# Attention scores with one head per 32 partitions and a causal mask added by TensorE, in an 8-core attention and expert block

## The chip, the cores and the metric

The kernel runs on 8 NeuronCores of one Trainium2 chip, with no communication between them. Each core takes 2 of the 16 sequences. The metric is the device time in microseconds of the slowest core.

## The reference

For x of shape (16, 512, 128) the block returns x + attention(xn) + experts(xn), where xn is the layer norm of x over 128 features.

- Attention has 16 heads of 8 features. `scores = q·k / sqrt(8) + slope(head) * (key - query)`, a causal mask sets every score with key > query to minus infinity, then softmax over keys, weights times v, and an output projection. q, k, v have biases.
- The experts: 32 routed experts with 64 hidden units each, of which each token takes 8 (chosen within 2 of 4 groups) with normalised sigmoid weights, and one shared expert. Each is `silu(x Wg) * (x Wu)` times Wd.

All is in float32. The kernel keeps the precision by splitting an operand into a part rounded to the format fp32r and the rest.

## The kernel before

A core handles B = 2 sequences of S = 512 tokens, as 4 tiles of 128. The five engines run instruction streams written out by hand, which meet at semaphores.

**Expert stage.** A unit is one pair of experts (or the shared expert): `project_unit` (lines 967 to 992) makes a gate and an up product of 128 hidden rows by 512 tokens, each as `three_passes` (lines 938 to 941) of fp32r matmuls. ScalarE applies silu (`gate`, line 471), VectorE multiplies (`hide`, line 741), GpSimd multiplies by the routing weights (`weigh`, line 384), and `down` (line 1006) adds the unit's output into `sums_ps` with a plain fp32 matmul, which the profile counts as two. There are 34 units; `schedule()` places two downs beside each unit from unit 16 on. The projections to q, k and v, and the first maxima, stand between the units.

**Attention stage.** 16 heads by 2 sequences make NG = 8 groups of 4 heads, n = 0 to 7. The features of a group lie on 120 to 128 partitions of `kq_rows`: three blocks of 32 rows (high k by high q, low k by high q, high k by low q), then rows for the row maxima, for the position term, and four rows of steps that mask blocks above the diagonal coarsely. SyncE's DMAs (`fill_rows`, line 318) put them there, and GpSimd's DMA brings the fixed rows. So that one matmul gives the products of 4 heads, `set_apart` and `q_set_apart` write 4 copies of the rows, each zeroed outside its own head's rows (lines 410, 493, 570 and 763; on GpSimd, ScalarE and VectorE).

For each group:

1. `maxima` (line 1035): 10 matmuls of a query tile by a key tile for 4 heads, 128x512 each, two to a use of two PSUM banks. In the 4 on the diagonal `mask_diagonal` (line 1024) adds a 128x512 product of identity and mask. VectorE reduces each use over keys (`maximum`, lines 784 and 786).
2. `split_maxima` and `turn_maxima` (line 1046): the maxima, in two parts, are transposed, ScalarE moves them into rows of q (`move_maxima`, line 485), and `q_set_apart` makes the 4 copies of q.
3. `scores` (line 1056): 10 matmuls of 128x512 with key tile on the partitions, so that the maximum is subtracted in the product. ScalarE takes the exponential of each (line 562). GpSimd's `clear_diagonal` (line 434) sets what is above the diagonal to 0 in the 4 diagonal blocks; in the last group `mask_diagonal` does that instead.
4. `multiply` (line 1083): values times weights for a key tile, 4 matmuls whose outputs are 32 partitions each (column tiles of the array), two passes each.
5. `turn_sums` (line 935), then `divide` on VectorE.

The order of TensorE's work is written out at lines 1175 to 1230: while group n is scored, the maxima of n + 1 and the first of n + 2 are made between. A bank is reused when `score_free` or `max_free` says so. The line at the centre of both products is:

```python
last = pe.matmul(out.rearrange("p (j q) -> p j q", j=PER), k_rows[n % GROUPS][rows, tile(kb)], q_apart[n % 2][rows, :, tile(qb)], start=True, stop=not whole)
```

## Time and profile before

| What | Value |
|---|---|
| Median of 3 runs | 198.2 us (198.13 to 198.58) |
| Profiled execution, its own time | 196.72 us |
| Its span, slowest core | 195.0 us |
| TensorE busy | 176.7 us (91% of the span) |
| VectorE busy | 128.7 us (66%) |
| GpSimd busy | 111.6 us (57%) |
| ScalarE busy | 103.5 us (53%) |

The rows below are of the profiled execution on its slowest core. The span runs from the first to the last instruction; 1.7 us of the execution's own time lie around it. PE is TensorE's matmuls, PEld its weight loads, DVE is VectorE, ACT ScalarE, POOL GpSimd, SPq the queue of SyncE's DMAs. A matmul's recorded duration includes the time in which its last results leave the array, so neighbours overlap: the distance between starts tells the rate.

### The profile page before, as it was taken

To read this page: it belongs to the slowest core of one execution; us is meant where nothing else is said; L and a number is where in the kernel's file an instruction comes from. 1 tells how busy PE (TensorE), PEld (TensorE's weight loads), DVE (VectorE), ACT (ScalarE), POOL (GpSimd) and SP (SyncE) were. 2 spreads that over 40 slices of the span, in tenths; PEclk is the share of its full clock that TensorE was granted. 3 is DMA by queue.
4 is the path that set the end of the run, shared out by engine and by line. 5 is a ranking of instruction groups with operands and counts; after the bars stand their busy time and mean duration, and the time that the engine had idled before them with its cause. 6 is when DMAs were issued, how large, how long until landed. Compare 5 with 4: busy or idle time off the path is not lost.

```text
span 195.0 us, 2726 instructions; the slowest of 8 cores (192.7 to 195.0 us)
## 1 busy us (share of the span) xinstructions
PE 176.7 (91%) x872; PEld 107.8 (55%) x872; DVE 128.7 (66%) x263; ACT 103.5 (53%) x203; POOL 111.6 (57%) x117
## 2 busy tenths in 40 slices
PE   5795878997999979999999999999998999998993
PEld 2274545864775646666666554646464557462442
DVE  1439999998533385354585299798888887885202
ACT  2385434563123241312355358787877876877860
POOL 3649411028942999972556717869695949534200
PEclk9998799999999999999999999999999999999999
DMA  4899500079989257992000003031301201000001
GB/s 116 213 300 219 169 2 0 30 208 235 235 201 241 69 174 197 211 219 62 0 0 3 0 0 73 10 63 21 74 6 37 49 0 54 5 0 0 0 3 54
DMA packets 11750, 17.32 MB, mean 89 GB/s; under 512 B 1976, under 2 KB 5432, under 8 KB 11576
## 3 DMA queue, kind: packets, MB, share of 16 engines
q1 hardware_dynamic: 11688, 16.63, 34.5%
q0 software_dynamic: 48, 0.52, 1.2%
q8 instruction: 7, 0.11, 0.2%
q14 instruction: 7, 0.06, 0.1%
HBM read 13.35 MB, written 0.66 MB: 72 GB/s over the span
## 4 chain that ended last, share of the span: by engine, by line
PE 63%; DVE 19%; ACT 7%; issue 4%; DMA 3%; SPq 2%; DVEq 0%; ACTq 0%
PE sums_ps L1006 14%; PE score_pair L1056 10%; DVE gate_up L763 7%; PE sums_ps L1083 6%; PE quad L1035 5%; PE quad L939 5%; PE quad L941 5%; PE quad L940 5%; ACT kq_rows L485 3%; DMA raw<-in_wu 3%; PE quad L1024 3%; PE misc_ps L935 2%; ACT hidden L562 2%; DVE hidden L741 2%; PE score_pair L1035 1%
## 5 line engine op out<-in xcount | busy, mean ns | idle before, releaser
L562 ACT ACTIVATE hidden<-score_pair 128x512 f32<-128x512 f32 x76 | 43.7, 597 | 18.8 <-PE score_pair L1056 16.6
L384 POOL TENSOR_TENSOR hidden<-hidden,raw 128x512 f32<-128x512 f32 x32 | 40.9, 1304 | 13.1 <-DVE hidden L741 10.6
L471 ACT ACTIVATE hidden<-quad 128x512 f32<-128x512 f32 x34 | 20.4, 600 | 50.5 <-PE quad L941 50.4
L741 DVE TENSOR_TENSOR hidden<-quad,hidden 128x512 f32<-128x512 f32 x34 | 23.3, 689 | 27.2 <-PE quad L941 23.9
L939 PE MATMUL quad<-xt_hi,gate_up 128*128 128x512 f32 x66 | 34.4, 521 | 6.0 <-DVE hidden L741 6.0
L786 DVE TENSOR_REDUCE parts<-quad 128x4 f32<-128x1024 f32 x28 | 33.9, 1222 | 8.0 <-PE quad L1035 7.7
L410 POOL TENSOR_TENSOR gate_up<-kq_rows,const 128x512 fp32r<-128x512 f32 x31 | 33.5, 1097 | 3.2 <-ACT kq_rows L485 3.2
L1056 PE MATMUL score_pair<-gate_up,kq_rows 120*128 120x512 f32 (+1 forms) x76 | 31.9, 452 | 3.0 <-DVE gate_up L763 2.7
L1006 PE MATMUL sums_ps<-hidden,wd 128*128 128x512 f32 x68 | 32.8, 592 | 0.0
L434 POOL TENSOR_SCALAR_AFFINE_SELECT hidden<-hidden 128x512 f32<-128x512 f32 x28 | 17.8, 634 | 21.7 <-ACT hidden L562 21.7
L941 PE MATMUL quad<-xt_lo,gate_up 128*128 128x512 f32 x66 | 26.6, 403 | 0.0
L940 PE MATMUL quad<-xt_hi,gate_up 128*128 128x512 f32 x66 | 26.5, 402 | 0.0
L1035 PE MATMUL quad<-gate_up,kq_rows 120*128 120x512 f32 x70 | 23.9, 409 | 0.1
L1056 PEld LDWEIGHTS score_pair<-gate_up,kq_rows 120*128 120x128 f32 (+1 forms) x76 | 13.9, 190 | 16.4 <-ACT hidden L562 6.8
L1083 PE MATMUL sums_ps<-hidden,values 128*32 128x256 f32 (+3 forms) x240 | 21.4, 437 | 0.4 <-ACT hidden L562 0.4
L763 DVE TENSOR_SCALAR gate_up<-kq_rows,const 128x512 fp32r<-128x512 f32 x22 | 19.5, 927 | 2.9 <-ACT kq_rows L485 2.5
L939 PEld LDWEIGHTS quad<-xt_hi,gate_up 128*128 128x128 f32 x66 | 12.7, 193 | 15.5 <-DVE hidden L741 9.3
L1006 PEld LDWEIGHTS sums_ps<-hidden,wd 128*128 128x128 f32 x68 | 12.6, 189 | 7.5 <-issue 4.9
L940 PEld LDWEIGHTS quad<-xt_hi,gate_up 128*128 128x128 f32 x66 | 12.8, 194 | 5.8 <-issue 4.1
L1035 PEld LDWEIGHTS quad<-gate_up,kq_rows 120*128 120x128 f32 x70 | 13.2, 190 | 3.3 <-issue 1.0
L374 POOL TENSOR_TENSOR gate_up<-raw,gate_up 128x512 fp32r<-128x512 f32 (+2 forms) x10 | 10.9, 1114 | 6.4 <-ACT gate_up L450 6.4
L941 PEld LDWEIGHTS quad<-xt_lo,gate_up 128*128 128x128 f32 x66 | 12.7, 192 | 3.0
(138 smaller groups left out, 200.7 us busy)
## 6 DMA issues: line engine op xcount, KB each, us to landing
raw<-wt_rows SPq DMA_DIRECT2D x32, 256.0 KB, 5.0
kq_rows<-kq_split SPq DMA_DIRECT2D x24, 128.0 KB, 3.1
wd<-in_wd SPq DMA_DIRECT2D x1, 1088.0 KB, 12.9
raw<-in_wg SPq DMA_DIRECT2D x3, 256.0 KB, 6.7
raw<-in_wu SPq DMA_DIRECT2D x3, 256.0 KB, 7.9
x_rows<-in_x SPq DMA_DIRECT2D x2, 256.0 KB, 4.8
kq_rows<-in_fixed POOLq DMA_DIRECT2D x1, 512.0 KB, 10.8
out<-result SPq DMA_DIRECT2D x1, 256.0 KB, 2.3
```

What stands on the lines that cost most here:

```text
L384: pool.tensor_tensor(slot, slot, spread[:, c % SPREAD_RING, r % CHUNK, :], ALU.mult).then_inc(weighted, 1)
L410: pool.tensor_tensor(out[n % 2][:, j, :], rows[n % GROUPS].bitcast(F32), mask, ALU.mult).then_inc(done, 1)
L562: act.activation(weights[:, kb, :, qb * P:(qb + 1) * P], bank("score", n, p).rearrange("p (j q) -> p j q", j=PER), ACT.Exp).then_inc(score ...
L763: V.tensor_scalar(out[n % 2][:, j, :], rows[n % GROUPS].bitcast(F32), const[:, own + j:own + j + 1], None, ALU.mult).then_inc(done, 1)
L786: V.tensor_reduce(out[:, (4, 5, 3, None, 2)[r], :], ps.rearrange("p i (j k) -> p j i k", j=PER), AX.XY, ALU.max, negate=True).then_inc(don ...
L939: pe.matmul(out, lhs[0], rhs[0], start=True, stop=False)
L940: pe.matmul(out, lhs[1], rhs[0], start=False, stop=False)
L941: return pe.matmul(out, lhs[0], rhs[1], start=False, stop=True)
L1006: pe.matmul(ffn_ps[:, :], wd[:, tile(u)], hidden[:, k % HIDDEN_RING, :], start=u == 0, stop=u == UNITS - 1).then_inc(summed, 1)
L1035: last = pe.matmul(out.rearrange("p (j k) -> p j k", j=PER), q_rows[g][0:ROWS, tile(qb)], k_apart[n % 2][0:ROWS, :, tile(kb)], start=True, ...
L1056: last = pe.matmul(out.rearrange("p (j q) -> p j q", j=PER), k_rows[n % GROUPS][rows, tile(kb)], q_apart[n % 2][rows, :, tile(qb)], start= ...
L1083: last = pe.matmul(out[32 * j:32 * j + 32, (first - start) * P:(end - start) * P], values[:, b, at:at + 32], weights[:, kb, j, first * P:e ...
```

## The change

Each head of a group gets 32 partitions of its own: 24 rows of high and low products, 2 for the maxima and 6 for positions. No zeroed copies are then needed, as a matmul contracts the 32 rows of one head only (`head_rows`). The rows are put there by TensorE: `spread_rows` multiplies 32 rows of the projections by fixed 0/1 matrices, 6 matmuls of 128x512 for two groups, and ScalarE moves two banks at a time (`move_rows`). `fill_rows`, `set_apart`, `q_set_apart`, `split_qk`, `clear_diagonal` and `mask_diagonal` are gone.

`maxima` and `scores` now go by 6 uses each: a row of tiles (three kinds of width: 512 columns; 384 and another 128; 256) for two heads, in two banks. After the products of the two heads every diagonal block gets the mask by a matmul of 128 columns over all 128 rows (identity by mask), in every group. `turn_maxima` makes the whole shifted q of the group in PSUM (one matmul of 512 columns, 4 of 128), and ScalarE moves it (`move_shifted`). Scores and maxima share three pairs of banks in turn. Weights are held twice, so exponentials wait for the multiply of two groups ago. GpSimd begins `weigh` only when 15 units are hidden, and has nothing after the expert stage. VectorE takes the low parts of k and q from PSUM (`split_kq`). In the listing `pair(...)` is the two banks of a use.

```diff
+MAXIMA = [(3, 0), (3, 1), (2, 0), (2, 1), (1, 0), (1, 1)]
+SCORES = [(0, 0), (0, 1), (1, 0), (1, 1), (2, 0), (2, 1)]
...
+kq_rows = held("kq_rows", [P, 2, NG, S], F32R)
+q_shifted = held("q_shifted", [P, 2, S], F32R)
...
 score_pair = outer.enter_context(nc.psum_tensor("score_pair", [P, 2, S], F32))
-score_ps = [score_pair[:, n, :] for n in range(2)]
+pairs = [quad[:, 0:2, :], quad[:, 2:4, :], score_pair[:, :, :]]
...
-SPLIT_ATTENTION_AT, QK_AT, VALUES_AT, ROWS_AT = 10, ((12, 13), (19, 21)), (17, 18), (12, 13, 15, 18)
-K_APART_AT, MAXIMA_AT, MAX_TURN_AT, Q_APART_AT = ((21, 22, 22, 22), (25, 29, 33, 31)), (23, 24, 25, 27, 28), 30, (31, 31, 30, 31)
...
+SPLIT_ATTENTION_AT = 8
...
+BESIDE = [(9, ("kq", 0, 0)), (11, ("spread", 0, 0, 0)), (12, ("spread", 0, 0, 1)), (13, ("kq", 0, 1)), (15, ("spread", 0, 1, 0)), (16, ("spread", 0, 1, 1)), (17, ("values", 0))]
+BESIDE += [(18, ("kq", 1, 0)), (20, ("spread", 1, 0, 0)), (21, ("spread", 1, 0, 1)), (22, ("kq", 1, 1)), (24, ("spread", 1, 1, 0)), (25, ("spread", 1, 1, 1)), (26, ("values", 1))]
+BESIDE += [(27 + i, ("max", 0, i)) for i in range(6)]
+TURN_AT = 33
+AHEAD = 4
...
+USES = [(2, use) for _, use in BESIDE]
+slots = [("max", 1, i) for i in range(AHEAD)]
+for n in range(NG - 1):
+    for i in range(NS):
+        slots.append(("score", n, i))
+        if i < NM - AHEAD:
+            slots.append(("max", n + 1, i + AHEAD))
+        elif n + 2 < NG:
+            slots.append(("max", n + 2, i - (NM - AHEAD)))
+USES += [((i + 1) % 3, use) for i, use in enumerate(slots)]
+USES += [((2, 1)[i % 2], ("score", NG - 1, i)) for i in range(NS)]
...
-    def fill_rows(n):
...
...
-        pool.wait_ge(hidden_full, k + 1)
+        pool.wait_ge(hidden_full, max(k + 1, LAG))
...
-    def split_qk(n):
...
-        pool.tensor_tensor(kq_split[:, LO_OF[n % 2], :].bitcast(F32R), qk_full[:, :], kq_split[:, HI_OF[n % 2], :], ALU.subtract).then_inc(qk_lo_full, 1)
...
-    def set_apart(n, js, rows, own, out, done):
...
-            pool.tensor_tensor(out[n % 2][:, j, :], rows[n % GROUPS].bitcast(F32), mask, ALU.mult).then_inc(done, 1)
...
-    def clear_diagonal(n, kb):
...
...
+    def move_shifted(n):
+        act.wait_ge(misc_full, MISC_READY["q", n])
+        act.copy(q_shifted[:, n % 2, :], misc_ps[:, :]).then_inc(misc_free, 1)
...
+    def move_rows(b, w, half):
+        g = b * GROUPS + 2 * half
+        act.wait_ge(pair_full, FULL_AT["spread", b, w, half])
+        act.copy(kq_rows[:, w, g:g + 2, :], pair("spread", b, w, half)).then_inc(act_free, 1)
...
+    def exponentials(n, i):
+        kb, h = SCORES[i]
+        if n == 0:
+            act.wait_ge(summed, ALL_UNITS - HIDDEN_RING + -(-2 * (h + 1) * COLUMNS // S))
+        elif n == 1:
+            act.wait_ge(summed, ALL_UNITS)
+        else:
+            act.wait_ge(multiplied, (n - 1) * TILES)
+        act.wait_ge(pair_full, FULL_AT["score", n, i])
+        width = (S, S, 2 * P)[kb]
+        act.activation(weights[n % 2][:, 2 * h:2 * h + 2, SEGMENT[kb]:SEGMENT[kb] + width], pair("score", n, i)[:, :, 0:width], ACT.Exp).then_inc(act_free, 1)
...
+    def split_kq(b, w):
...
+        V.scalar_tensor_tensor(kq_lo[:, :], pair("kq", b, w)[:, 0, :], (bk, bq)[w][:, 0:1], kq_hi[:, :].bitcast(F32), ALU.add, ALU.subtract).then_inc(dve_free, 1)
...
+    def maximum(n, i):
+        qb, h = MAXIMA[i]
+        dve.wait_ge(pair_full, FULL_AT["max", n, i])
+        if n:
+            dve.wait_ge(max_split, n)
+        ps = pair("max", n, i)
+        last = V.tensor_reduce(max_rows[:, qb, 2 * h:2 * h + 2], ps[:, :, 0:(qb + 1) * P], AX.X, ALU.max, negate=True)
+        if qb == 2:
+            last = V.tensor_reduce(max_rows[:, 0, 2 * h:2 * h + 2], ps[:, :, 3 * P:], AX.X, ALU.max, negate=True)
+        last.then_inc(dve_free, 1)
...
+    def take_pair(*use):
...
+        assert planned == use, (planned, use)
+        before = last_on.get(p)
+        if before in ACT_FREE:
+            pe.wait_ge(act_free, ACT_FREE[before])
+        elif before:
+            pe.wait_ge(dve_free, DVE_FREE[before])
...
+    def spread_rows(b, w, half):
+        if (b, w, half) == (0, 0, 0):
+            pe.wait_ge(fixed_in, 16)
+        out = take_pair("spread", b, w, half)
+        pe.wait_ge(dve_free, DVE_FREE["kq", b, w])
+        parts = [(F_SPREAD + 2 * w * P, kq_hi), (F_SPREAD + (2 * w + 1) * P, kq_lo), (F_FIXED + w * P, fixed[:, F_ROWS:])]
+        for r, (at, source) in enumerate(parts):
+            for i in range(2):
+                rows = slice((2 * half + i) * BLOCK, (2 * half + i + 1) * BLOCK)
+                last = pe.matmul(out[:, i, :], fixed[rows, at:at + P], source[rows, :], start=r == 0, stop=r == len(parts) - 1)
+        last.then_inc(pair_full, 1)
...
-    def mask_diagonal(out, which):
-        return pe.matmul(out.rearrange("p (j c) -> p j c", j=PER), ident_r[:, :], masks[:, which, :].unsqueeze(1).to_broadcast([P, PER, P]), start=False, stop=True)
...
-    def maxima(n, r):
...
-            last = pe.matmul(out.rearrange("p (j k) -> p j k", j=PER), q_rows[g][0:ROWS, tile(qb)], k_apart[n % 2][0:ROWS, :, tile(kb)], start=True, stop=qb != kb)
-            if qb == kb:
-                last = mask_diagonal(out, 0)
-            if n == 0:
-                last.then_inc(score_full, 1)
...
+    def head_rows(j):
+        return slice(32 * j, 32 * j + 32)
+    def maxima(n, i):
+        qb, h = MAXIMA[i]
+        out = take_pair("max", n, i)
+        if i == 0 and n in (0, GROUPS):
+            pe.wait_ge(act_free, ACT_FREE["spread", n // GROUPS, 1, 1])
+        blocks = [(qb, 0)] + ([(0, 3 * P)] if qb == 2 else [])
+        for block, (t, at) in enumerate(blocks):
+            for j in range(2):
+                rows = head_rows(2 * h + j)
+                pe.matmul(out[:, j, at:at + (t + 1) * P], kq_rows[rows, 1, n, tile(t)], kq_rows[rows, 0, n, 0:(t + 1) * P], start=block == 0, stop=False)
+        for t, at in blocks:
+            for j in range(2):
+                last = pe.matmul(out[:, j, at + t * P:at + (t + 1) * P], fixed[:, F_IDENT:F_IDENT + P], fixed[:, F_MASK:F_MASK + P], start=False, stop=(t, at) == blocks[-1])
+        last.then_inc(pair_full, 1)
...
-        take_misc("max", n)
-        pe.transpose(misc_ps[:, 0:P], max_cols[:, :, :].rearrange("p t r -> p (t r)"), ident).then_inc(misc_full, 1)
...
-    def scores(n, p):
...
-        last = pe.matmul(out.rearrange("p (j q) -> p j q", j=PER), k_rows[n % GROUPS][rows, tile(kb)], q_apart[n % 2][rows, :, tile(qb)], start=True, stop=not whole)
-        if whole:
-            last = mask_diagonal(out, 1)
-        last.then_inc(score_full, 1)
...
+        take_misc("q", n)
+        ident_r = fixed[:, F_IDENT:F_IDENT + P]
+        pe.matmul(misc_ps[:, :], ident_r, kq_rows[:, 1, n, :], start=True, stop=False)
+        for i in range(TILES):
+            last = pe.matmul(misc_ps[:, tile(i)], max_cols[:, i, :], ident_r, start=False, stop=i == TILES - 1)
+        last.then_inc(misc_full, 1)
...
+    def scores(n, i):
+        kb, h = SCORES[i]
+        out = take_pair("score", n, i)
+        if i == 0:
+            pe.wait_ge(misc_free, MISC_FREE["q", n])
+        blocks = [(kb, 0)] + ([(3, 3 * P)] if kb == 1 else [])
+        for block, (t, at) in enumerate(blocks):
+            for j in range(2):
+                rows = head_rows(2 * h + j)
+                pe.matmul(out[:, j, at:at + S - t * P], kq_rows[rows, 0, n, tile(t)], q_shifted[rows, n % 2, t * P:], start=block == 0, stop=False)
+        for t, at in blocks:
+            for j in range(2):
+                last = pe.matmul(out[:, j, at:at + P], fixed[:, F_IDENT:F_IDENT + P], fixed[:, F_LOWER:F_LOWER + P], start=False, stop=(t, at) == blocks[-1])
+        last.then_inc(pair_full, 1)
...
     def multiply(n, kb):
...
-        pe.wait_ge(score_free, bank_use["score", n, 0] + SCORED[kb])
-        if n < NG - 1:
-            pe.wait_ge(masked, n * TILES + kb + 1)
+        pe.wait_ge(act_free, ACT_FREE["score", n, {0: 1, 1: 3, 3: 3, 2: 5}[kb]])
...
-                last = pe.matmul(out[32 * j:32 * j + 32, (first - start) * P:(end - start) * P], values[:, b, at:at + 32], weights[:, kb, j, first * P:end * P],
-                                 start=kb == 0, stop=kb == end - 1)
+                column = SEGMENT[kb] - kb * P
+                last = pe.matmul(out[32 * j:32 * j + 32, (first - start) * P:(end - start) * P], values[:, b, at:at + 32], weights[n % 2][:, j, column + first * P:column + end * P],
+                                 start=kb == 0, stop=kb == (2 if end == TILES else end - 1))
```

On TensorE, in the attention stage, while group 1 is scored. Before, from the last multiply of group 0 (score_pair gets scores, quad maxima, masks come by L1024, L1083 multiplies):

```order
L1083 MATMUL sums_ps<-hidden,values 32x128 x4
L1056 MATMUL score_pair<-gate_up,kq_rows 128x512
L1035 MATMUL quad<-gate_up,kq_rows 128x512
L1024 MATMUL quad<-masks,ident_r 128x512
L1035 MATMUL quad<-gate_up,kq_rows 128x512
L1024 MATMUL quad<-masks,ident_r 128x512
L1056 MATMUL score_pair<-gate_up,kq_rows 128x512 x2
L1035 MATMUL quad<-gate_up,kq_rows 128x512 x2
L1024 MATMUL quad<-masks,ident_r 128x512
L935 MATMUL misc_ps<-const,sums_t 128x128 x4
```

The same place in the changed program (L947 scores with mask L950, L923 maxima with mask L926, L975 multiplies, L933 and L935 the shifted q):

```order
L975 MATMUL sums_ps<-hidden,values 32x256 x4
L947 MATMUL quad<-q_shifted,kq_rows 128x512 x2
L950 MATMUL quad<-fixed 128x128 x2
L923 MATMUL score_pair<-kq_rows 128x256 x2
L926 MATMUL score_pair<-fixed 128x128 x2
L947 MATMUL quad<-q_shifted,kq_rows 128x384 x2
L947 MATMUL quad<-q_shifted,kq_rows 128x128 x2
L950 MATMUL quad<-fixed 128x128 x4
L923 MATMUL quad<-kq_rows 128x512 x2
L926 MATMUL quad<-fixed 128x128 x2
L933 MATMUL misc_ps<-kq_rows,fixed 128x512
L935 MATMUL misc_ps<-fixed,max_cols 128x128 x4
```

Where 24 matmuls of 512 columns made the scores and maxima of a group, 64 narrower ones do now: 32 over the rows of one head, 32 of 128 columns over all rows, and the two kinds alternate 12 times a group.

On TensorE, in the expert stage, at unit 12. Before, the logits stood between a unit and the projection to k:

```order
L954 MATMUL misc_ps<-gate_w,xt_raw 128x32 x4
L939 MATMUL score_pair<-xt_hi,wqk_hi 128x512
L940 MATMUL score_pair<-xt_hi,wqk_lo 128x512
L941 MATMUL score_pair<-xt_lo,wqk_hi 128x512
```

In the changed program the projection to k has moved to unit 9, and the spreading of its rows follows the logits:

```order
L833 MATMUL misc_ps<-gate_w,xt_raw 128x32 x4
L902 MATMUL score_pair<-kq_hi,fixed 128x512 x2
L902 MATMUL score_pair<-kq_lo,fixed 128x512 x2
L902 MATMUL score_pair<-fixed 128x512 x2
L818 MATMUL quad<-xt_hi,gate_up 128x512
```

Six matmuls are inserted at each of the units 11, 12, 15, 16, 20, 21, 24 and 25; they took the place of DMAs.

## Rows read from the trace of the kernel before

**Rows 1.** The page: busy us (share of span) xinstructions; the last chain's shares by engine.

```profile
PE 176.7 (91%) x872; PEld 107.8 (55%) x872; DVE 128.7 (66%) x263; ACT 103.5 (53%) x203; POOL 111.6 (57%) x117
...
PE 63%; DVE 19%; ACT 7%; issue 4%; DMA 3%; SPq 2%; DVEq 0%; ACTq 0%
```

**Rows 2.** Busy time by stretch: expert stage, then the attention rounds of groups 1 and 2.

```profile
60.00:80.00 20.00, 18.63 (x64) 11.42 (x63) 10.70 (x15) 6.06 (x11) 16.24 (x13) 1.00 0.68 168
80.00:95.00 15.00, 15.00 (x56) 9.99 (x55) 7.56 (x11) 3.84 (x7) 9.27 (x8) 1.00 0.55 135
...
121.40:131.30 9.90, 9.46 (x64) 5.35 (x63) 8.41 (x13) 7.72 (x17) 7.76 (x10) 1.00 0.19 39
131.30:141.20 9.90, 9.46 (x62) 5.38 (x61) 8.39 (x13) 7.71 (x17) 7.73 (x10) 1.00 0.23 50
```

**Rows 3.** The chain that ended last, one round on: start us, us, what.

```profile
120.23 0.50 PE score_pair L1056
...
130.16 0.50 PE score_pair L1056
```

**Rows 4.** Waits of TensorE: us in total, times, longest.

```profile
PE score_pair L1056 <- DVE gate_up L763: 2.7, 6, 0.5
...
PE score_pair L1035 <- DVE gate_up L763: 1.4, 1, 1.4
```

**Rows 5.** Timeline of TensorE, matmuls (PE) and weight loads (PEld): start us, us.

```profile
120.23 0.19 PEld L1056 LDWEIGHTS score_pair<-gate_up,kq_rows 128*128 128x128 f32 x1 [0.92 <-DVE gate_up L763]
120.34 0.42 PEld L1035 LDWEIGHTS quad<-gate_up,kq_rows 120*128 120x128 f32 x2
...
121.03 0.40 PE L1056 MATMUL score_pair<-gate_up,kq_rows 120*128 120x512 f32 x1
121.36 0.16 PEld L1083 LDWEIGHTS sums_ps<-hidden,values 128*32 128x32 f32 x8 [0.37 <-issue]
121.36 0.42 PE L1083 MATMUL sums_ps<-hidden,values 128*32 128x128 f32 x8
121.72 0.19 PEld L1056 LDWEIGHTS score_pair<-gate_up,kq_rows 120*128 120x128 f32 x1 [0.20 <-issue]
121.72 0.50 PE L1056 MATMUL score_pair<-gate_up,kq_rows 120*128 120x512 f32 x1
122.06 0.40 PE L1035 MATMUL quad<-gate_up,kq_rows 120*128 120x512 f32 x1
122.06 0.19 PEld L1024 LDWEIGHTS quad<-masks,ident_r 128*128 128x128 f32 x1
122.29 0.39 PE L1024 MATMUL quad<-masks,ident_r 128*128 128x512 f32 x1
```

**Rows 6.** Groups of instructions by shape, 120 to 180 us: count, busy us, mean ns, idle before.

```profile
L1083 PE MATMUL sums_ps<-hidden,values 128*32 128x512 f32 x48 | 6.4, 605 | 0.0
L1083 PE MATMUL sums_ps<-hidden,values 128*32 128x384 f32 x48 | 5.1, 498 | 0.0
...
L1083 PE MATMUL sums_ps<-hidden,values 128*32 128x128 f32 x48 | 2.6, 285 | 0.0
```

**Rows 7.** Timeline of TensorE in the round of group 2.

```profile
126.94 0.27 PE L1046 MATMUL misc_ps<-const,max_cols 128*128 128x128 f32 x1
```

**Rows 8.** Timeline of TensorE around the output projection: plain fp32, 128 columns.

```profile
160.28 1.16 PE L1101 MATMUL misc_ps<-wo,heads_t 128*128 128x128 f32 x8
161.20 0.48 PE L1056 MATMUL score_pair<-gate_up,kq_rows 128*128 128x512 f32 x1
```

**Rows 9.** Timeline of TensorE in the expert stage at units 14 and 15.

```profile
44.99 0.50 PE L939 MATMUL quad<-xt_hi,gate_up 128*128 128x512 f32 x1 [1.56 <-DVE hidden L741]
```

**Rows 10.** The costliest groups of the page on the other engines.

```profile
L562 ACT ACTIVATE hidden<-score_pair 128x512 f32<-128x512 f32 x76 | 43.7, 597 | 18.8 <-PE score_pair L1056 16.6
L384 POOL TENSOR_TENSOR hidden<-hidden,raw 128x512 f32<-128x512 f32 x32 | 40.9, 1304 | 13.1 <-DVE hidden L741 10.6
...
L786 DVE TENSOR_REDUCE parts<-quad 128x4 f32<-128x1024 f32 x28 | 33.9, 1222 | 8.0 <-PE quad L1035 7.7
L410 POOL TENSOR_TENSOR gate_up<-kq_rows,const 128x512 fp32r<-128x512 f32 x31 | 33.5, 1097 | 3.2 <-ACT kq_rows L485 3.2
...
L434 POOL TENSOR_SCALAR_AFFINE_SELECT hidden<-hidden 128x512 f32<-128x512 f32 x28 | 17.8, 634 | 21.7 <-ACT hidden L562 21.7
```

More of the change, by code:

```diff
@@ L248, in program @@
+        PAIR_OF = {use: p for p, use in USES}
+        FULL_AT = {use: n + 1 for n, (_, use) in enumerate(USES)}
+        BY_ACT = [use for _, use in USES if use[0] in ("spread", "score")]
+        BY_DVE = [use for _, use in USES if use[0] not in ("spread", "score")]
+        ACT_FREE, DVE_FREE = {u: n + 1 for n, u in enumerate(BY_ACT)}, {u: n + 1 for n, u in enumerate(BY_DVE)}
+        misc_use = {u: n for n, u in enumerate(MISC)}
         MISC_READY = {u: n + 1 for u, n in misc_use.items()}
@@ L250, in program, with pair @@
         MISC_FREE = {u: n + 1 for n, u in enumerate(u for u in MISC if u[0] != "xt")}
-        BANK_READY = {u: n + 1 for u, n in bank_use.items()}
-        def bank(*use):
-            if use[:2] == ("score", NG - 1):
-                return (score_ps + [quad[:, 2, :], quad[:, 3, :]])[use[2] % 4]
-            return score_ps[bank_use[use] % 2]
+        def pair(*use):
+            return pairs[PAIR_OF[use]]
         HALF = TILES // 2
@@ L524, in _ @@
                 gate(k)
-                for b in range(B):
-                    for w in range(2):
-                        if k == QK_AT[b][w] + 1:
-                            round_qk(2 * b + w)
+                for at, use in BESIDE:
+                    if k == at and use[0] == "kq":
+                        round_kq(*use[1:])
+                    if k == at and use[0] == "spread":
+                        move_rows(*use[1:])
                 if k == XT1:
@@ L609, in _ @@
             move_sums(n - 1)
-            for p in range(2, 9):
-                exponentials(n, p)
+            for i in range(2, NS):
+                exponentials(n, i)
             half_moves(0)
-            exponentials(n, 9)
             half_moves(1)
@@ L851, in _ @@
             for k, weighing in STEPS:
-                for b in range(B):
-                    if k == VALUES_AT[b] + 1:
-                        move_values(b)
                 if UNITS + DOWN_LAG in weighing:
@@ L1259, in fixed_rows @@
-    return rows
+    f = np.zeros((P, F_END), np.float32)
+    p = np.arange(P)
+    f[:, F_IDENT:F_IDENT + P] = np.eye(P)
+    f[:, F_MASK:F_MASK + P] = np.where(p[None, :] > p[:, None], -1e30, 0)
+    f[:, F_LOWER:F_LOWER + P] = np.where(p[:, None] > p[None, :], -1e30, 0)
+    spread, given = f[:, F_SPREAD:F_FIXED].reshape(P, 4, P), f[:, F_FIXED:F_ROWS].reshape(P, 2, P)
+    for part, copies in enumerate(((0, 2), (1,), (0, 1), (2,))):
+        for i in range(P):
+            head, d = i % BLOCK // DH, i % DH
+            for r in copies:
+                spread[i, part, 32 * head + r * DH + d] = 1
@@ new lines, in fixed_rows @@
+    for g in range(GROUPS):
+        ones, positions = g * BLOCK, g * BLOCK + 1
+        f[ones, F_ROWS:], f[positions, F_ROWS:] = 1, np.arange(S)
+        for j in range(PER):
+            head, at = g * PER + j, 32 * j + R_ALIBI
+            k, q = given[:, 0, at - 2:at + 4], given[:, 1, at:at + 4]
+            k[ones, 0:2] = 1
+            k[positions, 2:4] = 1
+            k[ones, 4], k[ones, 5] = -high[head], -low[head]
+            q[ones, 0], q[ones, 1] = high[head], low[head]
+            q[positions, 2:4] = 1
@@ L1262, in constants @@
+    return f
 def constants():
     c = np.zeros((P, C_END), np.float32)
[L1265 removed]
     c[:, C_IDENT:C_IDENT + P] = np.eye(P)
[L1267 to L1273 removed]
```

455 lines of the change are left out of this document (129 added, 326 removed).

## The prediction

> **What bounds the kernel now.** I read the page's busy shares first: TensorE is busy for 91% of the span, and 63% of the chain that ended last is its matmuls [rows 1]. The table by stretch says where: in the expert stage from 60 to 95 us PE is busy all the time or nearly, and in an attention round it works 9.46 of 9.90 us, while VectorE has 8.4, ScalarE 7.7 and GpSimd 7.8 of it [rows 2]. The chain returns to the first score matmul of a group every 130.16 − 120.23 = 9.93 us [rows 3]; so one round is 9.9 us, and seven follow each other. In a round the one wait is TensorE's for VectorE's copies of q, 2.7 us in 6 rounds; in the expert stage there is one of 1.4 us for the copies of k [rows 4]. What GpSimd does ends nothing directly. So the change must be priced on TensorE: it takes work from the engines that TensorE seldom waits for, and gives TensorE more instructions.
>
> **Unit prices, all from TensorE's timeline.** Matmuls of 512 columns in fp32r start 0.23 us apart (122.06, 122.29) [rows 5]. The four shapes of the multiply differ by (605 − 285) / 3 = 107 ns for 128 columns [rows 6]. Plain fp32 takes twice the time of fp32r per column, so a stream is 0.21 us at 512 columns, 0.16 at 384, 0.11 at 256 and 0.05 at 128. A load of 128 weight columns takes 0.11 us: the second load starts 0.11 after the first where nothing hides it (120.23, 120.34) [rows 5]. With 512 columns behind it a load is hidden; with 128 it is not.
>
> The third price is the change between tiled and whole array. The multiply is tiled by columns. The matmul before it starts at 121.03 and has streamed at 121.24, but the next load starts only at 121.36: 0.12 us are lost. On the way back the load at 121.72 is not ahead of time, and its matmul is recorded with 0.50 us in place of 0.40, its successor 0.34 behind in place of 0.23: a load of 0.11 is exposed [rows 5]. With 128 weight columns in the tiled part too, a round trip costs 0.12 + 0.11 + 0.11 = 0.34 us. The Trainium skill says in TensorEngine Tiling (Array Packing), Key Properties, that changing the tiling mode drains the engine. The row agrees (0.12 us on the way in), though no row here shows row tiles.
>
> **The new uses.** Each of the 12 uses of a group has one round trip. The load of the second head's weights delays its matmul by 0.11, and both then stream side by side; that tiles do run side by side the multiply shows, where 4 matmuls of two passes with 128 columns, 8 x 0.11 us one by one, take 121.72 − 121.36 = 0.36 us [rows 5].
> - Wide (512 + 512): 0.21 + 0.11 = 0.32; two masks, the first load in the round trip, 0.11 + 0.05 = 0.16; with 0.34 it is **0.82 us**.
> - Middle (384, 384, 128, 128): three loads before the last, 3 x 0.11 + 0.05 = 0.38; four masks 3 x 0.11 + 0.05 = 0.38; 0.34: **1.10 us**.
> - Narrow (256 + 256): 0.22 + 0.16 + 0.34 = **0.72 us**.
>
> One of each for two heads is 2.64, so 5.28 us for the scores of a group and as much for its maxima. Before, scores were 10 x 0.23 = 2.30 and maxima with 4 masks 14 x 0.23 = 3.22; in the last group scores had 4 masks too.
>
> **The sum.**
> 1. Scores: 7 x (5.28 − 2.30) + (5.28 − 3.22) = +22.9 us.
> 2. Maxima: 8 x (5.28 − 3.22) = +16.5. None of both lies beside other work, as TensorE is the bound in these stretches.
> 3. The shifted q in place of one transpose: 0.23 + 4 x 0.11 = 0.67 against 0.11 (the transpose starts at 126.94 [rows 7], its successor's load with it), 8 x 0.56 = +4.5.
> 4. Spreading: 8 times six matmuls, 3 x 0.21 + 0.11 + 0.34 = 1.08 each, 8.6. The first ones fall where TensorE stood 1.56 us for VectorE's products [rows 9], with its latency 1.8 us, which I take off: +6.8. From unit 16 on nothing hides them.
> 5. Waits that go: 2.7 + 1.4 us, and behind each of the 7 the 0.18 us in which the last matmul left the array: −5.4. What is late next is nothing: TensorE is behind the others.
> 6. VectorE loses two copies of q per group and the four of k for the first, and keeps the same 5120 columns of maxima per group (5 x 1.22 us [rows 10]). ScalarE exponentiates the same 5120 columns in 6 instructions instead of 10 at 0.60, plus 0.6 for q_shifted in place of copies and moves: below the 7.7 of today. GpSimd loses the clears and copies (17.8 + 33.5 us [rows 10]). All lie under a round that grows: 0. The cover is TensorE's own length; without it ScalarE at up to 7.7 us would bound a round. The new tie of exponentials to the multiply of two groups ago is met a round early.
> 7. Later start of GpSimd's `weigh`: 0. A product is 1.3 us [rows 10], and downs come no faster than one in 3 x 0.23 + 2 x 0.43 = 1.55 us (two beside each unit, in plain fp32), so the backlog is not caught. Twenty-four DMAs of rows go and the fixed rows grow; nothing on the chain waits for either: 0.
>
> Sum +45.3 on the profiled execution's own 196.72 us (span 195.0 plus 1.7 around it) gives 242.0. It stood 1.5 us under the median of the three runs, so I forecast **243.5 us** against 198.2. A round should become 9.93 + 2.98 + 2.06 + 0.56 − 0.6 = 14.9 us.
>
> **Unknown prices, from both sides.** The mode change for row tiles: nothing, or the 0.34 of column tiles; I take the row, as it is the same array and the only tiled one seen. A gain is excluded: a load can't come before its place is free. The stagger of the second head: 0 to 0.21 (one after the other); I take the load, 0.11. A 128-column fp32r matmul: no row has one. Plain fp32 with 128 columns takes 0.11 a pass with its load (8 in 161.20 − 160.28 = 0.92 us [rows 8]); below lies 0.05, above the 0.23 of 512 columns. I take 0.11, load-bound, which is nearest in shape.
>
> **Rivals.**
> - *Heads start together.* Loads of different row tiles overlap as well. The stagger goes, 0.11 + 0.22 + 0.11 per set of three, 4 sets a group: −1.76 x 8 − 0.9 = −15.0, **228.5 us**. For it: the four column tiles start within 0.16 us, though their loads have 32 columns each, not 128. The same page of the Trainium skill states that different tiles can execute loads and matmuls in parallel; by that alone this case would be the likeliest.
> - *No drain.* Row tiles change without loss and loads set the pace: wide 4 x 0.11, middle 8 x 0.11, narrow 4 x 0.11, 3.52 us per kind and group. Scores +8.8, maxima +2.4, q +4.5, spreading 8 x 0.66 − 1.8 = +3.5, waits −5.4: +13.8, **212 us**. Against: the 0.12 and 0.11 above.
> - *Narrow fp32r is slow.* If 128 columns stream in 0.21, masks cost +0.27, +0.47 and +0.27, the middle's second products +0.16: 1.17 x 4 + 0.5 = 5.2 a group, x 8 = +41, **285 us**.
> - *The tiles don't run side by side*, so that the change is not what its name says: wide +0.10, middle +0.05, 4.8 us in all, spreading +4.3: **252.6 us**.
> - *Faster.* Loads hide wholly behind the other row tiles' streams, with no drain: wide 0.32, middle 0.43, narrow 0.21, 1.92 per kind and group. Scores −4.0, maxima −10.4, q (0.42 − 0.11) x 8 = +2.5, spreading +3.3, waits −5.4: −14.0, **184 us**, with rounds of 8.0, which ScalarE's 7.7 just allows. It decides from 0.41 us per use on average (the 45.1 us of today less the 5.9 of items 3 to 5 over 96 uses). Against: masks are whole-array matmuls, whose load of 0.11 has only 0.05 of stream to hide under.
>
> **How the numbers follow.** Forecast 0.40, together 0.15, no drain 0.18, one after the other 0.05, slow narrow 0.10, faster 0.10, and 0.02 that gains and costs cancel. The range leaves out faster and slow narrow: from a little under the no-drain case, 206, to 262, above the serial one. About 0.2% can be told from no change.
>
> **What would show it.** After: L947 and L923 matmuls in pairs about 0.1 us apart; a gap of some 0.1 us before the first and before the mask; masks L926 and L950 0.11 apart; rounds near 14.9 us with PE waiting for nobody; DVE and ACT at about half. Wrong if rounds are under 10 us, if two heads' matmuls start 0.23 apart, or if PE waits for ACT or DVE in each round.

## The result and the profile after

The changed kernel takes **313.66 us** (median of 4 runs, 312.32 to 315.44) against 198.39 us before: a ratio of 1.58, with a 95% interval of 1.57 to 1.60. The forecast was 243.5 us with a range to 262. The sign was right and the size was not: +115.3 us instead of +45.3. A fifth execution, in which one die stood at a lower clock than the other, took 323.55 us and is not in the median.

The page of the slowest core, core 2: span, busy shares, the granted clock in 40 slices of 7.8 us, and the shares of the chain that ended last.

```profile
span 310.5 us, 3351 instructions; the slowest of 8 cores (277.6 to 310.5 us)
...
PE 292.5 (94%) x1268; PEld 180.8 (58%) x1268; DVE 118.5 (38%) x261; ACT 96.0 (31%) x139; POOL 55.9 (18%) x54
...
PEclk9795999999999999855555555555555555555955
...
PE 87%; DVE 7%; ACT 2%; issue 1%; DMA 1%; POOL 0%; DVEq 0%; ACTq 0%; POOLq 0%
```

TensorE is the bound as forecast: 94% busy, 87% of the chain, the other engines at 18 to 38%. The new thing is the row PEclk. Before, it had 9 in every slice of the attention stage; here it falls to 5, the level of 1.2 GHz, when that stage begins, and on this core stays there but for one slice near the end. The mean granted clock of the cores is 0.70 to 0.80 in this execution, where it was 0.97 to 1.00:

```profile
core 2: 310.5 us, clock 0.704
...
core 7: 277.6 us, clock 0.803
```

These are the slowest and the fastest core. They run the same program on clocks of 0.704 and 0.803. By stretch, on core 2 (stretch, length, then busy PE, PEld, DVE, ACT, POOL, granted clock, DMA share, GB/s), against [rows 2]:

```profile
100.00:120.00 20.00, 20.00 (x87) 12.51 (x86) 10.36 (x16) 4.18 (x7) 7.63 (x6) 1.00 0.00 0
120.00:140.00 20.00, 19.02 (x83) 11.79 (x85) 8.71 (x12) 6.43 (x7) 0.00 (x0) 0.75 0.00 1
140.00:160.00 20.00, 20.00 (x91) 11.75 (x91) 6.49 (x11) 4.74 (x7) 0.00 (x0) 0.50 0.00 0
160.00:180.00 20.00, 20.00 (x92) 11.63 (x92) 5.34 (x9) 5.29 (x7) 0.00 (x0) 0.50 0.00 1
```

At the low clock PE is recorded busy for all 20 us. In the stretch of the fall it has 19.02, with one wait of 0.98 us for ScalarE, and the stretch before it is busy throughout at 1.00. So it is no idle TensorE that keeps the clock down. Nor is the wait what makes the difference: all eight cores have it within a few microseconds of the first fall, but the kernel of experiment 2 has the same wait, 1.3 us long, at a clock that stays at 1.00, and the one of experiment 8 with two small matmuls per use has no such wait and the clock falls.

The fastest core, core 7, does not stay at the low level. A whole round on it, then one part of that round at each level:

```profile
147.60:164.50 16.90, 16.90 (x107) 10.39 (x107) 7.24 (x12) 6.38 (x9) 0.00 (x0) 0.80 0.00 1
149.60:151.60 2.00, 2.00 (x9) 1.44 (x8) 0.00 (x0) 0.78 (x1) 0.00 (x0) 0.50 0.00 0
155.60:157.60 2.00, 2.00 (x19) 1.04 (x17) 1.07 (x2) 0.56 (x1) 0.00 (x0) 1.00 0.00 0
```

The clock rises and falls again within the round, TensorE never waits, and the round takes 16.9 us. On core 2 a round, from one shifted q to the next, looks like this:

```profile
134.49 0.73 PE L933 MATMUL misc_ps<-kq_rows,fixed 128*128 128x512 f32 x1
158.48 0.73 PE L933 MATMUL misc_ps<-kq_rows,fixed 128*128 128x512 f32 x1
182.47 0.73 PE L933 MATMUL misc_ps<-kq_rows,fixed 128*128 128x512 f32 x1
```

It takes 24.0 us, all of it at 0.50, against 9.93 before [rows 3] and 14.9 in the forecast. The prices of the uses can be read at both clocks in this one execution. First at 1.00, where the attention stage begins; then at 0.50, later:

```profile
127.06 0.50 PE L947 MATMUL score_pair<-q_shifted,kq_rows 32*128 32x512 f32 x2
127.49 0.44 PE L950 MATMUL score_pair<-fixed 128*128 128x128 f32 x2
127.86 0.38 PE L923 MATMUL quad<-kq_rows 32*128 32x256 f32 x2
128.17 0.44 PE L926 MATMUL quad<-fixed 128*128 128x128 f32 x2
128.54 0.50 PE L947 MATMUL quad<-q_shifted,kq_rows 32*128 32x512 f32 x2
...
219.19 0.79 PE L923 MATMUL quad<-kq_rows 32*128 32x384 f32 x4
219.91 1.11 PE L926 MATMUL quad<-fixed 128*128 128x128 f32 x4
220.95 0.66 PE L975 MATMUL sums_ps<-other_weights,values 128*32 128x128 f32 x8
221.54 0.79 PE L947 MATMUL score_pair<-q_shifted,kq_rows 32*128 32x512 f32 x2
222.26 0.69 PE L950 MATMUL score_pair<-fixed 128*128 128x128 f32 x2
222.88 0.58 PE L923 MATMUL quad<-kq_rows 32*128 32x256 f32 x2
223.39 0.69 PE L926 MATMUL quad<-fixed 128*128 128x128 f32 x2
224.01 1.08 PE L975 MATMUL sums_ps<-other_weights,values 128*32 128x256 f32 x8
```

A wide use takes 127.86 − 127.06 = 0.80 us at the full clock (forecast 0.82), a narrow one 0.68 (0.72). At the low clock it is 222.88 − 221.54 = 1.34 for wide, 1.76 for middle and 1.13 for narrow: 4 x 4.23 = 16.9 us for scores and maxima of a group, where 10.6 were forecast. The streams double, and so does much of what lies between them.

The weight loads of the two heads do overlap. Two of them together are recorded for 0.18 us, where loads of the whole array are staggered by 0.11 [rows 5]:

```profile
118.92 0.18 PEld L923 LDWEIGHTS quad<-kq_rows 32*128 32x128 f32 x2 [0.76 <-issue]
118.92 0.49 PE L923 MATMUL quad<-kq_rows 32*128 32x512 f32 x2
119.34 0.30 PEld L926 LDWEIGHTS quad<-fixed 128*128 128x128 f32 x2 [0.24 <-issue]
119.34 0.44 PE L926 MATMUL quad<-fixed 128*128 128x128 f32 x2
```

Both heads' matmuls together are recorded for 0.49 us, of which one alone behind an exposed load has 0.50 [rows 5]. The next load stands at 0.42 after the first. An exposed load (0.11) and the stream (0.21) make 0.32 of it, so 0.10 us is lost here at the way out of the tiles, where I had put 0.12 at the way in alone.

### The profile page after: what moved, and what is told of

Its sections match the earlier page's. It is cut to its first block, busy times and chain, and to the rows that moved or that the text cites. A ratio compares the mean times of both kernels' runs of the same rounds, so it can differ in the third digit from the quotient of the medians.

```text
span 310.5 us, 3351 instructions; the slowest of 8 cores (277.6 to 310.5 us)
## 1 busy us (share of the span) xinstructions
PE 292.5 (94%) x1268; PEld 180.8 (58%) x1268; DVE 118.5 (38%) x261; ACT 96.0 (31%) x139; POOL 55.9 (18%) x54
## 4 chain that ended last, share of the span: by engine, by line
PE 87%; DVE 7%; ACT 2%; issue 1%; DMA 1%; POOL 0%; DVEq 0%; ACTq 0%; POOLq 0%
PE sums_ps L975 11%; PE sums_ps L885 10%; PE quad L950 7%; PE quad L926 6%; PE quad L947 6%; PE quad L923 6%; PE score_pair L926 4%; PE quad L818 4%; PE quad L819 4%; PE quad L820 4%; PE score_pair L950 4%; PE score_pair L923 3%; PE score_pair L947 3%; PE misc_ps L814 3%; PE score_pair L902 2%; PE misc_ps L935 2%
## 5 line engine op out<-in xcount | busy, mean ns | idle before, releaser
L675 DVE TENSOR_REDUCE max_rows<-quad 128x2 f32<-128x1024 f32 (+2 forms) x28 | 28.4, 1015 | 64.6 <-PE quad L926 64.6
L675 DVE TENSOR_REDUCE max_rows<-score_pair 128x2 f32<-128x512 f32 (+2 forms) x20 | 17.6, 878 | 43.7 <-PE score_pair L926 43.5
L478 ACT ACTIVATE hidden<-quad 128x1024 f32<-128x1024 f32 (+1 forms) x16 | 13.4, 837 | 39.0 <-PE quad L950 39.0
L947 PEld LDWEIGHTS quad<-q_shifted,kq_rows 32*128 32x128 f32 x80 | 10.3, 279 | 25.3 <-issue 10.6
L478 ACT ACTIVATE other_weights<-quad 128x1024 f32<-128x1024 f32 (+1 forms) x15 | 12.4, 824 | 39.0 <-PE quad L950 39.0
L950 PE MATMUL quad<-fixed 128*128 128x128 f32 x80 | 24.4, 427 | 0.0
L950 PEld LDWEIGHTS quad<-fixed 128*128 128x128 f32 x80 | 18.7, 306 | 8.1 <-issue 8.0
L926 PE MATMUL quad<-fixed 128*128 128x128 f32 x72 | 21.3, 414 | 0.0
L926 PEld LDWEIGHTS quad<-fixed 128*128 128x128 f32 x72 | 16.2, 294 | 8.6 <-issue 8.2
L947 PE MATMUL quad<-q_shifted,kq_rows 32*128 32x256 f32 (+3 forms) x80 | 20.6, 555 | 0.0
L923 PE MATMUL quad<-kq_rows 32*128 32x512 f32 (+3 forms) x72 | 19.6, 584 | 0.0
L975 PE MATMUL sums_ps<-hidden,values 128*32 128x512 f32 (+3 forms) x128 | 19.4, 696 | 0.0
L975 PE MATMUL sums_ps<-other_weights,values 128*32 128x128 f32 (+3 forms) x112 | 17.3, 711 | 0.0
```

Of the source, the lines that this page charges most:

```text
L478: act.activation(weights[n % 2][:, 2 * h:2 * h + 2, SEGMENT[kb]:SEGMENT[kb] + width], pair("score", n, i)[:, :, 0:width], ACT.Exp).then_in ...
L675: last = V.tensor_reduce(max_rows[:, qb, 2 * h:2 * h + 2], ps[:, :, 0:(qb + 1) * P], AX.X, ALU.max, negate=True)
L923: pe.matmul(out[:, j, at:at + (t + 1) * P], kq_rows[rows, 1, n, tile(t)], kq_rows[rows, 0, n, 0:(t + 1) * P], start=block == 0, stop=False)
L926: last = pe.matmul(out[:, j, at + t * P:at + (t + 1) * P], fixed[:, F_IDENT:F_IDENT + P], fixed[:, F_MASK:F_MASK + P], start=False, stop=( ...
L947: pe.matmul(out[:, j, at:at + S - t * P], kq_rows[rows, 0, n, tile(t)], q_shifted[rows, n % 2, t * P:], start=block == 0, stop=False)
L950: last = pe.matmul(out[:, j, at:at + P], fixed[:, F_IDENT:F_IDENT + P], fixed[:, F_LOWER:F_LOWER + P], start=False, stop=(t, at) == blocks ...
```

## The experiments

Two theories stood at the start. **A**: the clock falls because the matmuls of scores and maxima use 32 rows of the array. **B**: it falls because the short masks and the changes of tiling leave the array without a stream for part of the time. Times are medians; where the cores of one kernel disagree on the clock, the lowest and highest run stand beside it. Experiments 4, 6, 7 and 9 ran on another chip than the rest; the kernel before took 198.3 us on that one and 198.5 to 198.6 on the other.

### 1. No masks

The mask matmuls of scores and of maxima are left out, as here for the scores:

```diff
-for t, at in blocks:
-    for j in range(2):
-        last = pe.matmul(out[:, j, at:at + P], fixed[:, F_IDENT:F_IDENT + P], fixed[:, F_LOWER:F_LOWER + P], start=False, stop=(t, at) == blocks[-1])
```

> The changed kernel without any of the 128-column mask matmuls in scores and maxima: the causal mask is left out of the computation. Theory A (clock falls because of the matmuls over 32 rows): the granted clock of the attention stage stays low, at or near 0.50, and only the masks' own time goes, at the low clock about 0.6 us of a wide or narrow use and 1.0 of a middle one, 8.8 us a group, so 313 - 70 = about 243 us. Theory B (clock falls because short mask matmuls and changes of tiling leave the array without a stream): with the masks gone two uses follow each other without a change, the clock goes back to 1.00 and a group's scores and maxima take about 3 us, so about 185 us.

Measured: 220.97 us (218.71 to 225.1), cores' clock 0.83 to 0.92. Between both: A had asked for 0.50 in the attention stage, B for 1.00. Its stretches:

```profile
140.00:160.00 20.00, 18.68 (x144) 9.01 (x146) 14.15 (x24) 11.95 (x17) 0.00 (x0) 0.83 0.00 1
160.00:180.00 20.00, 18.23 (x139) 9.11 (x138) 13.69 (x23) 11.75 (x16) 0.00 (x0) 0.83 0.00 1
```

Without masks the only changes of tiling left are those around multiplies, turns and the shifted q, and TensorE waits for VectorE and ScalarE now and then. Waits of that size alone do not lower the clock: the kernel of experiment 5 waits more and keeps it.

```profile
130.00:140.00 10.00, 8.79 (x56) 5.62 (x55) 8.13 (x7) 6.82 (x15) 5.40 (x5) 1.00 0.19 41
```

The masks, their own time and their changes of tiling together, carry most of the loss, 92.7 us of 115.3, but not all: this kernel falls below the full clock with products over 32 rows.

### 2. Whole rows

```diff
 def head_rows(j):
-    return slice(32 * j, 32 * j + 32)
+    return slice(0, P)
...
-V.tensor_copy(hi, max_rows[:, :, :]).then_inc(max_high, 1)
+V.tensor_scalar(hi, max_rows[:, :, :], 0.25, None, ALU.mult).then_inc(max_high, 1)
```

(and the low part of the shift is set to zero.)

> The changed kernel with every score and maxima matmul contracted over all 128 rows instead of 32 (the four heads' products are summed, and the shift by the maximum is scaled to fit), same columns, same number of matmuls, same masks; no row tiles in these, so no change of tiling but the multiply's. Theory A: the clock returns to 1.00 and a group's scores and maxima take 4 x (0.68 + 1.0 + 0.44) = 8.5 us, so about 228 us. Theory B: masks are as short and as many as before, so the clock stays clearly under 1.00 in the attention stage and the time over 265 us.

Measured: 235.6 us, ratio 1.185 (1.178 to 1.193), clock 0.96 to 0.99 on all cores, and 1.00 in the rounds:

```profile
160.00:180.00 20.00, 20.00 (x164) 15.30 (x166) 10.52 (x19) 8.88 (x12) 0.00 (x0) 1.00 0.01 2
```

It has the same masks, as short and as many, and twice the stream time, one head after the other. So short masks as such do not lower the clock; B in that form falls. But the edit changes three things at once: the 32 rows and all changes of tiling around the masks are gone, and the products stream for twice as long. Experiments 6 to 8 part them.

### 3 and 4. Filler streams

```diff
+for _ in range(2):    # one in the first run
+    pe.matmul(out[:, 0, :], fixed[:, F_IDENT:F_IDENT + P], kq_rows[:, 1, n, :], start=True, stop=True)
 blocks = [(kb, 0)] + ([(3, 3 * P)] if kb == 1 else [])
```

One filler per use:

> The changed kernel with one more whole-array matmul of 512 columns ahead of the products of each of the 96 uses, overwritten by them. If what the array does between the row tiles holds the clock (A and B both allow it): clock near 1.00, 96 x 0.23 = 22 us of added work on the 240 us that the changed kernel would take at the full clock, about 262 us, faster than the 313 without the added work. If the clock is not held: 0.43 us each, 313 + 41 = 354 us.

Measured: 327.6 us (301.57 to 332.53), so a miss in the time of either case. The cores divide: in the profiled execution they have clocks of 0.85 to 0.96 and spans of 274.7 to 300.6 us. On the slowest core the same rounds run at both levels:

```profile
180.00:200.00 20.00, 20.00 (x78) 11.80 (x74) 4.52 (x8) 4.73 (x6) 0.00 (x0) 0.50 0.00 1
200.00:220.00 20.00, 20.00 (x115) 11.11 (x111) 6.27 (x12) 5.77 (x7) 0.00 (x0) 0.83 0.00 1
220.00:240.00 20.00, 20.00 (x133) 11.85 (x132) 8.20 (x13) 7.35 (x10) 0.00 (x0) 1.00 0.00 1
```

The program is the same in each row; 78 to 133 matmuls fit into 20 us by the clock. Two fillers per use:

> The changed kernel with two more whole-array matmuls of 512 columns ahead of the products of each of the 96 uses. With one, the same rounds ran at 0.50 and at 1.00 in one execution. If whole-array streams between the row tiles hold the clock, two of them keep every core near 1.00 and the time is 240 + 96 x 2 x 0.23 = about 285 us, less than with one filler (327.6) and less than with none (313). If they don't, more work at the low clock: above 350 us.

Measured: 292.94 us (292.52 to 294.37), clock 0.97 to 0.99 on every core. With 192 matmuls more than the changed kernel it is 20.7 us faster. It also gives an estimate of the changed kernel at the full clock. At the spacing of 0.23 us for each filler it is 292.9 less 192 x 0.23, 248.8 us. The rows of this run price them a little higher; a middle use with its two fillers:

```profile
162.18 0.68 PE L946 MATMUL score_pair<-kq_rows,fixed 128*128 128x512 f32 x2
162.79 0.50 PE L951 MATMUL score_pair<-q_shifted,kq_rows 32*128 32x384 f32 x4
163.72 0.68 PE L920 MATMUL quad<-kq_rows,fixed 128*128 128x512 f32 x2
```

163.72 − 162.18 = 1.54 us against 1.02 without them, 0.26 each, which gives 243.0. So the forecast's 243.5 is within about 5 us of what the changed kernel would take at the full clock, by this estimate; the clock was not in it.

### 5. The mask of the scores by TensorE in the kernel before

```diff
-whole = qb == kb and n == NG - 1
+whole = qb == kb
...
-clear_diagonal(n, 0)
```

(all four clears and the wait for them go.)

> The kernel before with the second half of the change's name alone: the diagonal blocks of the scores get the mask by 128x512 matmuls in all groups, and GpSimd's clears are gone. Both theories: clock stays 1.00; 7 groups x 4 x 0.23 = +6.4 us on TensorE, less what the multiply no longer waits for GpSimd (0 to 0.3 us a group): 203 to 205 us against 198.4.

Measured: 206.22 us, ratio 1.037 (1.032 to 1.043), clock 0.97 to 1.00. The second half of the change's name costs 7.6 us by itself. That is above the expected 203 to 205 us; TensorE's waits for the copies of q grew:

```profile
PE score_pair L1052 <- DVE gate_up L759: 5.9, 6, 1.2
```

5.9 us where there were 2.7 [rows 4]. Why the copies came later stays open.

### 6 and 7. One tile used twice, and tiles of 64 rows

```diff
-return slice(32 * j, 32 * j + 32)
+return slice(64 * (j // 2), 64 * (j // 2) + 32)    # experiment 6; + 64 in 7
```

> The changed kernel with both heads of a use taken from the same 32 rows (the second head of each pair is left out, the first computed twice), so the two products stream one after the other in one row tile; masks, changes of tiling and counts as they were. Theory R (few rows at work: 32 of 128): each moment has 32 rows at work where there were 64, the clock is no higher than with the change, and the longer streams add 0.2 to 0.4 us a use: 330 to 350 us. Theory S (too small a share of time with any stream): streams last longer, so the clock rises above that of the changed kernel (0.69 to 0.81 over the whole), and the time falls below 313 us.

Measured: 338.93 us (337.44 to 345.17), clock 0.69 to 0.75. Both heads now stream one after the other through the same 32 rows. Longer streams did not raise the clock, so the theory that their shortness lowers it falls, and the time is the one that the theory of few rows gave.

> The changed kernel with 64 rows contracted in each product of scores and maxima (two heads' products are summed, the shift scaled to fit), one after the other in one tile of 64 rows; still a tiled mode, so every change of tiling stays, and streams last as in the run with one tile used twice. Theory R: 64 rows at work for as long as 128 would be; the clock is well above that run's, and if it is 1.00 the time is that of the whole rows, 235.6, plus 96 round trips of tiling at 0.2 to 0.3 us: 255 to 265 us. Theory S: the same clock as with one tile used twice, since the streams last as long.

Measured: 326.17 us (319.99 to 327.76), clock 0.73 to 0.78. A miss for the theory of few rows: twice the rows in the same streams lift the clock a little, by some 0.04 in the mean (0.715 to 0.758), and not to 1.00. Rows at work are a part of it, not the whole.

### 8. Whole rows with the changes of tiling put back

```diff
+pe.matmul(out[:, 0, 0:64], fixed[0:32, F_IDENT:F_IDENT + P], fixed[0:32, F_LOWER + 64:F_LOWER + P], start=False, stop=False)
 for t, at in blocks:
     for j in range(2):
         last = pe.matmul(...)
```

> The run with whole rows (235.6 us, clock 0.97 to 0.99; products over all 128 rows, two heads' rows summed with the others) plus one 64-column matmul over 32 rows between the products and the masks of each use, which adds zeros: the products stream over 128 rows, but the 96 round trips between tiled and whole array are back. Theory D (what lowers the clock is the array standing without a stream at the changes): the clock falls clearly under 0.97 in the attention stage and the time goes over 275 us. Theory T (it is the products in tiled mode themselves, 32 or 64 rows): the clock stays, and the time is 235.6 + 96 x 0.3 to 0.4 = 264 to 274 us.

Measured: 310.91 us (277.52 to 320.26). The cores divide again. The profiled execution:

```profile
core 4: 265.8 us, clock 0.994
core 5: 275.7 us, clock 0.950
core 6: 265.6 us, clock 0.981
core 7: 300.7 us, clock 0.850
```

A core that keeps the clock takes 265.6 us, one that loses it 300 and more. With no such matmul all cores kept it (experiment 2). With two per use:

> The same with a second such matmul ahead of the products, so 192 round trips. Theory D: lower clock still, over 330 us. Theory T: 0.97, and 293 to 312 us.

Measured: 407.58 us (387.74 to 408.89), clock 0.66 to 0.76; every core is low for most of the attention stage, and the slowest for nearly all of it:

```profile
PEclk9689989999999855555555555555565555555555
```

This shows the main part. There are products over all 128 rows, the same streams, masks and operands as in experiment 2; all that is added is short matmuls in tiled mode, and the clock goes from 0.98 to about 0.71. B holds in a new form: the changes of tiling lower the clock, the short masks do not. One control is missing, the same small matmuls over all 128 rows, without a change of tiling; so the small matmul and its two changes are told apart only by experiment 9, which takes changes away and leaves every matmul. Each of the 192 small matmuls streams 64 columns (0.03 us), so they are not the work that takes the time. From the core at 0.98 a round trip costs (265.6 − 228.7) / 96 = 0.38 us with its small matmul, or 0.32 against 234.9: those are the spans of the fastest and slowest core of experiment 2.

### 9. Fewer changes of tiling in the changed kernel

The rows of a use of scores and of the maxima behind it, then the masks of both:

```diff
+first = scores_rows(n, i)
+second = maxima_rows(m, r)
+scores_masks(*first)
+maxima_masks(*second)
```

> The changed kernel with the rows of a use of scores and of the use of maxima behind it issued together, then the masks of both: 41 of the 96 round trips between row tiles and whole array are gone, nothing else. If a round trip costs what the trace says (at the full clock about 0.3 us, at the low one 0.59: wide use 1.34 less 0.43 of streams and 0.32 of masks), 313 - 24 = about 289 us at unchanged clock; with more stream per time the clock can only rise, down to 228. If changes of tiling are free, 313 us.

Measured: 285.28 us (284.59 to 285.85), clock 0.76 to 0.81, that is 28.4 us less than the change for an order of issue alone. The edit makes 38 pairs, six in each of the groups 0 to 5 and two in group 6, so 38 round trips are gone and not the 41 of the expectation: 0.75 us for each. At the 0.59 that the expectation reads at the low clock they are worth 22 us; the rest fits a higher clock, 0.76 on the slowest core of the profiled execution where it was 0.70. It is the fastest form found with the change's full computation, and still 1.44 times the kernel before.

### 10. That with one filler

> The run with the rows of two uses issued together (285.3 us, clock about 0.77), with one whole-array matmul of 512 columns ahead of the score products of each of the 48 score uses. It adds whole-array streams at the places of 41 remaining pairs. If that is enough to hold 1.00: 243 (the changed kernel at the full clock) - 41 x 0.3 + 48 x 0.25 = about 243 us. If not: 285 + 48 x 0.45 = 307 us, or between, where some cores hold it and others not.

Measured: 294.16 us (286.02 to 306.72), clocks from 0.75 to 0.96. Too few fillers to hold the clock on every core: between the two cases, and slower than without. How many would do stays open.

### 11. Changes of tiling in the kernel before

```diff
 whole = qb == kb and n == NG - 1
+if p % 2:
+    pe.matmul(out[:, 0:64], ident_r[0:32, :], masks[0:32, 1, 64:P], start=True, stop=True)
```

(and one ahead of every second maxima matmul.)

> The kernel before with a 64-column matmul over 32 rows ahead of 75 of its score and maxima matmuls, overwritten by them: 10 to 11 changes of tiling a group and nothing else. Theory D at full strength: the clock falls in the rounds as with the change, over 240 us. Theory T: the clock stays at 1.00, 198.3 + 75 x 0.3 to 0.4 = 221 to 228 us. If the array keeps enough to stream between, D allows this too: then only the price of a round trip is read from it.

Measured: 224.62 us, ratio 1.124 (1.111 to 1.137), clock 0.97 to 1.00 in three executions; a fourth took 250.51 us with all cores at 0.83 to 0.85. So (224.62 − 198.52) / 75 = 0.35 us per round trip, or 0.32 from the two fastest executions alone (221.28 and 224.19), near the forecast's 0.34. Its cost is in the trace as in [rows 5], now with row tiles:

```profile
140.44 0.39 PE L1037 MATMUL quad<-gate_up,kq_rows 120*128 120x512 f32 x1
140.76 0.29 PE L1036 MATMUL quad<-masks,ident_r 32*128 32x64 f32 x1
140.99 0.50 PE L1037 MATMUL quad<-gate_up,kq_rows 120*128 120x512 f32 x1
```

The matmul at 140.44 has streamed by 140.65; the tiled one begins at 140.76 and the next whole one at 140.99, with its load exposed (0.50 instead of 0.39). Between two uses of 512 columns over 120 rows the clock mostly holds. The Trainium skill states in TensorEngine Tiling (Array Packing), Key Properties, that changing the tiling mode drains the engine; these rows agree with 0.35 us a round trip at the full clock, and experiment 9 with 28.4 us for 38 of them at a mostly low one.

## Why the prediction was wrong

- *What bounds*: right. TensorE in both stages, with the others at 18 to 38%, where about half was forecast for VectorE and ScalarE, and after the one wait of 0.98 us none of more than 0.2 in a round.
- *Item 1 and 2, unit costs of the uses*: right at the clock of 1.00 that they were read at: 0.80, 1.02 and 0.68 us against 0.82, 1.10 and 0.72. Middle is read on core 7, next rows. The composition was off: two heads start together, as the first rival had it, and the way out costs more. The two errors cancel, so that the prices came out right was in part luck.

```profile
129.05 0.50 PE L947 MATMUL quad<-q_shifted,kq_rows 32*128 32x384 f32 x4
129.47 0.66 PE L950 MATMUL quad<-fixed 128*128 128x128 f32 x4
130.07 0.49 PE L923 MATMUL quad<-kq_rows 32*128 32x512 f32 x2
```

- *The step that failed*: every duration was taken from rows at a granted clock of 1.00, and the sum held it there ("Sum +45.3 on the profiled execution's own 196.72 us"). No case asked whether the new mix of matmuls would keep it. It fell to 0.50 in the rounds, and a round took 24.0 us instead of 14.9 on the slowest core, 16.9 on the fastest. Between the first and the last shifted q of the attention stage (134.49 and 280.2) lie six rounds, and 6 x 9.1 is 55 of the 70 us that are missing; the uses ahead of and behind them ran mostly at the low clock too. None of the rivals named it; the upper end, 262, took its room from prices at the full clock.
- *The round trip of 0.34 us*: right, 0.32 to 0.38 measured. The drain was priced as lost time only. It also counts against the clock.
- *Narrow fp32r*: the rival falls. A narrow use at the full clock is 0.68 us with two masks in it. *No drain* and *faster* fall with the 0.10 us lost on the way out, *one after the other* with the two heads' 512 columns in 0.49 us.
- *Spreading*: 1.08 us forecast; at 40.23 the first spreading load starts and at 41.12 the next whole-array one, 0.89 us, with 0.11 of load behind it 1.00.

```profile
40.23 0.50 PE L902 MATMUL score_pair<-kq_hi,fixed 32*128 32x512 f32 x2
40.56 0.40 PE L902 MATMUL score_pair<-kq_lo,fixed 32*128 32x512 f32 x2
40.80 0.40 PE L902 MATMUL score_pair<-fixed 32*128 32x512 f32 x2
41.12 0.50 PE L818 MATMUL quad<-xt_hi,gate_up 128*128 128x512 f32 x1
```

- *The expert stage*: the last down ended at 111.6 us before (109.74 + 1.88) and at 127.1 now, 15.5 us later on the slowest core and 13.5 on core 7. By estimate from the prices above, 11 to 12 of that are spreading, the first maxima and the four uses of group 1 that now stand there. A few microseconds are left; TensorE waited 5.7 us for VectorE until 24.7 us and ran at the low clock behind it. What they are stays open.

What lowers the clock is shown in two parts. Changes of tiling: with whole rows, none, one and two per use give 0.96 to 0.99, 0.80 to 0.99 and 0.66 to 0.76 (experiments 2 and 8). Fewer rows at work: with 96 round trips and one stream after the other, products over 128, 64 and 32 rows give 0.80 to 0.99, 0.73 to 0.78 and 0.69 to 0.75 (experiments 8, 7 and 6). Only the step from 64 to 32 is clean: experiment 8 has small matmuls beside its products and ran on another chip. Experiment 1 shows products over 32 rows below the full clock without the masks' changes, though not without all changes. What the hardware counts to decide is not shown by any run here.

## What to carry to other kernels

A kernel that goes back and forth between tiled and whole-array matmuls pays 0.35 us a round trip here and can lose the full clock, even when TensorE is recorded busy all the time. Issue what has the same tiling together (38 round trips fewer gave 28.4 us), and before pricing a new mix of short or tiled matmuls from rows at the full clock, give a case of its own to the clock at 0.50. Look at the row of the granted clock first when a TensorE-bound kernel is far slower than its instructions add up to.
